# An audio tower on one core: both token parities in one instruction, fewer TensorE passes, transposed taps, and products of ones in TensorE's holes

## The chip, the core and the metric

The kernel runs on one core of a Trainium2 chip. A core has five engines that run in parallel and meet only in semaphores: PE (TensorE, matrix products into the PSUM memory), DVE (VectorE), ACT (ScalarE), POOL (GpSimd) and SP (SyncE, here the queue from which transfers are issued). PE loads a stationary operand (PEld, LDWEIGHTS) and streams a moving one past it. PSUM has 8 banks of 512 fp32 values in each of 128 partitions; SBUF is the working memory. The metric is device time in microseconds (us).

## The reference, cut to what matters

The input is `x` of shape (64, 250, 64), the output (64, 235, 64).

```python
w_eff = cos(phases) * w_real - sin(phases) * w_imag          # (64 out, 64 in, 16 taps)
h = conv1d_valid(x, w_eff)                                    # (64, 235, 64)
h = h + ssm(layernorm(h))                                     # sequences of length 1, 2 layers
h = h + moe(layernorm(h))

def ssm_block(x):                  # each layer, state 64, inner 128, with L = 1
    xs, gate = split(layernorm(x) @ in_w + in_b)
    xc = silu(xs * conv_w[last] + conv_b)
    dt, B, C = split(xc @ xproj_w)
    dt = softplus(dt @ dtproj_w + dtproj_b)
    y = dt * xc * sum(B * C) + D * xc          # h0 = 0, so A plays no part
    return (y * silu(gate)) @ out_w + out_b + x

def moe(x):                        # 8 experts, all computed, the best two weighed
    p = softmax(x @ gate_w + gate_b); cw = p where in top2(p) else 0
    return sum_e cw[e] * (gelu(x @ W1[e] + b1[e]) @ W2[e] + b2[e])
```

## The kernel before

The 64 batch rows are cut into 16 chunks of 4. Two neighbouring tokens (the two parities) lie in the two halves of the 128 partitions, 64 channels each, so a chunk is a tile of 128 x 472 (4 batch rows of 118 token pairs). Where a layer has 128 channels, each parity has a tile of 128 x 472 of its own: `xc`, `u0`, `ex`, `dt` and `gl` are 128 x 944, and `half(h)` picks a parity. The products of one parity fill one PSUM bank: `RING[l][0..1]` for layer l, `HID[0..1]` for the experts' hidden values, `HEAD` for convolution and first normalisation, `YB` for the sum over the experts.

A chunk passes these stages. `transpose_x` and `conv` (L939): nine products each of high x high, low x high and high x low parts, with which fp32 precision comes out of one-pass products (type F32R). `center` (L951), `ln_square`, `ln_variance` (L690), `ln_rows` on POOL (L435, the power -1/2), `ln_scale` (L705) and `turn` (L960) are a layer normalisation, done three times: before layer 0, layer 1 and the experts. `project_in` (L974), `silu_x` (L509), `silu_gate` (L515), `gated` on POOL (L445), `project_states` (L982), `states` (L521), `bc_product` (L728), `project_dt` (L988), `softplus_exp`, `clamp`, `softplus_ln`, `time_step` (L738), `spread_states` (L994, a product with a matrix of ones that sums the 64 states and spreads the sum), `by_state` (L744), `by_gate` (L750) and `project_out` (L1001, L1006) are a layer. `gate` (L1017), `gate_shift`, `gate_pick`, `gate_weigh`, `expert_weights` (L1024) and `weight_rows` (L819) give the weights of the experts; they go to DRAM and come back spread over 128 partitions as `cwb` (SP, eight transfers a chunk). For each expert e, `hidden` (L1042, six products), `gelu` (L548), `product` (L824) and `expert_out` (L1050) follow; there is one pair of banks `HID`, so `hidden(e+1)` waits for both `gelu`s of e. `expert_bias` (L1031) opens the sum, `expert_sum` and `tokens` (L1057) close it.

Products with F32R operands take one instruction; those with fp32 operands (L982, L988, L994, L1001, L1031, L1050) take two on the chip. Products with 64 rows (L974, L994, L1042) or 64 output columns (L982, L1001, L1050) use half of the array, and the other parity can have the other half.

The order of the work is written out by hand: each engine has a function `step` in which five chunks, c0 to c4, are at different stages, and `run_steps` calls it 20 times; for POOL and SP with other depths. Steps 5 to 15 are a loop (`Fori`), the rest is unrolled. In the timeline one period of the loop is one chunk.

Of the kernel before, what the change touches and what calls it, by code (L numbers as in the profile page):

```python
# [30 lines left out]
def audio_tower(nc, x, w_real, w_imag, phases, ln_w, ln_b, in_w, in_b, conv_w, conv_b, xproj_w,  # L31
# [23 lines left out]
    with ExitStack() as ctx:  # L55
# [7 lines left out]
        bank = [ctx.enter_context(nc.psum_tensor(f"bank{i}", [128, 512], F32)) for i in range(8)]  # L63
        HEAD = bank[0]
        RING = [[bank[1], bank[2]], [bank[3], bank[4]]]
        HID = [bank[5], bank[6]]
        YB = bank[7]
# [13 lines left out]
        wr_s = sb("wr_s", [COUT, CIN * K])  # L81
        wi_s = sb("wi_s", [COUT, CIN * K])
        ph = sb("ph", [COUT, 2, K])
        phk = sb("phk", [COUT, 2, K])
        cs = sb("cs", [COUT, 2, K])
        wk = sb("wk", [COUT, K + 3, CIN])
        wk2 = sb("wk2", [COUT, K, CIN])
# [15 lines left out]
        gwh = sb("gwh", [128, 2, E], F32R)  # L103
        gwl = sb("gwl", [128, 2, E], F32R)
        gbr = sb("gbr", [U, E])
# [5 lines left out]
        b2z = sb("b2z", [EP, 2, D])  # L111
# [26 lines left out]
        bcp = [sb(f"bcp{i}", [2 * DS, W]) for i in range(2)]  # L138

# [18 lines left out]
        cwt = sb("cwt", [U, NB, E])  # L158
        cwT = sb("cwT", [EP, W])
        cwb = sb("cwb", [128, E, 2, W])  # L160
# [5 lines left out]
        cw_dram = nc.dram_tensor("cw_rows", [EP, W], F32)  # L166
        cw_rows = cw_dram.rearrange("(p e) (a c) -> e a p c", e=E, a=1)


        conv_in = sem("conv_in")  # L170
# [9 lines left out]
        vcol_ready = sem("vcol_ready")  # L180
        wk_ready = sem("wk_ready")
        cwp_done = sem("cwp_done")
        xpT_done = sem("xpT_done")
# [3 lines left out]
        wk2_ready = sem("wk2_ready")  # L187
# [31 lines left out]
        bcp_ready = [sem(f"bcp_ready{i}") for i in range(2)]  # L219
        dt_done = [sem(f"dt_done{i}") for i in range(2)]  # L220
# [18 lines left out]
        cw_ready = sem("cw_ready")  # L239
        cwT_done = sem("cwT_done")  # L240
# [3 lines left out]
        experts_ready = sem("experts_ready")  # L244
        b2_done = sem("b2_done")
# [13 lines left out]
        def on(c, stage, *which):  # L259

            if c is not None:
                stage(*which, c)

# [4 lines left out]
        def angle(n):  # L268
            return cs[:, n, :].rearrange("o (k a) -> o k a", a=1).broadcast_to([COUT, K, CIN])

        def tap_banks():
            for b in range((JT + 3) // 4):
                j0, j1 = 4 * b, min(4 * b + 4, JT)
                yield b, slice(j0, j1), bank[1 + b][:, 0:(j1 - j0) * 128].rearrange("p (j m) -> p j m", m=128)

        def rows(p):
            return slice(p * D, (p + 1) * D)

# [12 lines left out]
        def run_steps(eng, step, depth):  # L291
            for t in range(depth + 1):
                step(*(t - k if t >= k else None for k in range(depth + 1)))
            with eng.Fori(1, NCH - depth) as i:
                step(*(i + depth - k for k in range(depth + 1)))
            for t in range(NCH, NCH + depth):
                step(*(t - k if t - k < NCH else None for k in range(depth + 1)))

        block = ctx.enter_context(nc.Block())

        conv_loads = [
            (ph[:, :, :], phases.rearrange("(a b k) -> a b k", a=1, b=1).broadcast_to([COUT, 2, K])),
            (wr_s[:, :], w_real.rearrange("o i k -> o (i k)")),
            (wi_s[:, :], w_imag.rearrange("o i k -> o (i k)")),
        ]
# [10 lines left out]
            (gbr[:, :], gate_b.rearrange("(a e) -> a e", a=1).broadcast_to([U, E])),  # L316
# [13 lines left out]
        for h in range(2):  # L330
            expert_zeroed.append((gwf[rows(h), h, :], gate_w))
            expert_zeroed.append((b2z[h * E:(h + 1) * E, h, :], b2))
        ALL_CONV = 16 * len(conv_loads)
        ALL_LAYER = 16 * len(layer_loads)
        ALL_EXPERT = 16 * (len(expert_loads) + len(expert_zeroed))


        @block.sync
        def _(sp):
# [3 lines left out]
            def load(c):  # L343
                if first(c):
                    return
                sp.wait_ge(xt_ready, c)
                sp.dma_start(xs[:, :, :], xv[:, bass.ds(c * G, G), :]).then_inc(s_x, 16)
# [13 lines left out]
            def cw_out(c):  # L361
                sp.wait_ge(cwT_ready, c + 1)
                sp.dma_start(cw_dram[:, :], cwT[:, :]).then_inc(cw_rows_in, 16)

            def cw_in(e, c):
                if e == 0:
                    sp.wait_ge(cw_rows_in, 16 * (c + 1))
                sp.dma_start(cwb[:, e, :, :], cw_rows[e].broadcast_to([128, 2, W])).then_inc(cwb_in[e], 16)
# [8 lines left out]
            def step(c0, c1, c2, c3, c4, c5, c6):  # L377
                on(c6, store)
                on(c4, keep_h2)
                on(c2, keep_c)  # L380
                on(c4, cw_out)
                on(c4, cw_in, 0)
                on(c4, cw_in, 1)
                on(c4, cw_in, 2)
                on(c0, load)
                on(c4, cw_in, 3)
# [5 lines left out]
            for dst, src in conv_loads:  # L392
                sp.dma_start(dst, src).then_inc(conv_in, 16)
# [746 lines left out]
```

## Time and profile before

| what | value |
|---|---|
| median of 3 runs | 779.74 us (778.3 to 780.62) |
| the profiled execution | 779.23 us |
| its span, first to last instruction | 777.4 us |
| PE / DVE / ACT / POOL busy | 702.1 / 579.6 / 479.5 / 214.2 us |
| TensorE's granted clock, mean | 0.968 of 2.4 GHz |
| DMA queues' share of 16 engines' span | 32% |

The profiled execution is 1.8 us longer than its span: that much lies outside the first and last instruction. The rows are those of this execution. "Busy" of a group of instructions is the time that they cover together; a matmul's own duration is longer than the distance from one to the next, as they are pipelined. "Idle before" is the engine's idle time ahead of a group, with what ended it behind the arrow.

### The profile page before, as it was taken

How to read it: one execution, taken by the hardware profiler on the slowest of the kernel's cores; microseconds unless marked ns; L12 is line 12 of the kernel's file. 1: busy time of each engine (PE TensorE's matmuls, PEld its weight loads, DVE VectorE, ACT ScalarE, POOL GpSimd, SP SyncE). 2: the span in 40 equal slices, each digit the busy share in tenths (PEclk: the TensorE clock that was granted, in tenths of full speed). 3: DMA queues.
4: the chain of work that ended last, by engine and by line, in shares of the span. 5: the costliest groups of instructions: out<-in, count | busy, mean ns of one | idle time of the engine just before them, and what ended most of it. 6: DMA issues, size and time to landing. Idle time of an engine off the chain costs nothing.

```text
span 777.4 us, 13476 instructions
## 1 busy us (share of the span) xinstructions
PE 702.1 (90%) x4017; PEld 412.5 (53%) x4017; DVE 579.6 (75%) x1134; ACT 479.5 (62%) x778; POOL 214.2 (28%) x167
## 2 busy tenths in 40 slices
PE   2685889999999999999999999999999999988866
PEld 1554455655655555655555555555555556454432
DVE  3234558889697887879797887878797887898644
ACT  2053547676667576667667666767667676776544
POOL 3113233324242331214242332313242322403100
PEclk9786989999999999999999999999999999999978
DMA  5000003325160705234160706143160706051633
GB/s 112 21 14 27 0 26 92 124 70 184 35 217 25 225 1 170 81 108 143 41 210 25 226 0 195 56 119 132 46 205 25 226 6 228 5 205 47 214 127 112
DMA packets 59520, 80.17 MB, mean 103 GB/s; under 512 B 5172, under 2 KB 59368, under 8 KB 59496
## 3 DMA queue, kind: packets, MB, share of 16 engines
q1 hardware_dynamic: 59496, 79.88, 32.0%
q8 instruction: 12, 0.20, 0.1%
q14 instruction: 12, 0.10, 0.0%
HBM read 67.80 MB, written 4.33 MB: 93 GB/s over the span
## 4 chain that ended last, share of the span: by engine, by line
PE 76%; issue 8%; DVE 7%; ACT 5%; POOL 3%; DMA 1%; ACTq 0%; SPq 0%; DVEq 0%; POOLq 0%
PE bank L1050 13%; PE bank L939 13%; PE bank L1042 12%; PE bank L974 6%; PE bank L988 6%; PE bank L982 6%; PE bank L951 5%; PE bank L1001 3%; ACT gl L548 2%; PE bank L1017 2%; POOL lnr L435 2%; PE bank L1031 2%; PE bank L960 2%; PE bank L1006 1%; DVE al L715 1%
## 5 line engine op out<-in xcount | busy, mean ns | idle before, releaser
L548 ACT ACTIVATE gl<-bank,vcol 128x472 f32<-128x472 f32 x256 | 154.9, 651 | 107.0 <-PE bank L1042 87.6
L824 DVE TENSOR_TENSOR gl<-gl,cwb 128x472 f32<-128x472 f32 x256 | 167.9, 684 | 18.6 <-DMA cwb<-cw_rows 12.6
L435 POOL TENSOR_TENSOR lnr<-lnve,nhalf 118x8 f32<-118x8 f32 x48 | 87.2, 1825 | 294.0 <-DVE lnve L699 244.4
L1050 PE MATMUL bank<-gl,w2s 128*64 128x472 f32 x512 | 126.2, 576 | 0.0
L445 POOL TENSOR_TENSOR u<-xc,u 128x472 f32<-128x472 f32 x64 | 74.3, 1189 | 185.7 <-ACT u L515 185.7
L1042 PE MATMUL bank<-ah,w1h 64*128 64x472 f32 x256 | 63.4, 491 | 21.9 <-ACT gl L548 18.9
L1042 PEld LDWEIGHTS bank<-ah,w1h 64*128 64x128 f32 x256 | 24.4, 187 | 84.4 <-ACT gl L548 63.8
L1050 PEld LDWEIGHTS bank<-gl,w2s 128*64 128x64 f32 x512 | 33.8, 136 | 58.6 <-issue 47.3
L515 ACT ACTIVATE u<-bank,bias_g 128x472 f32<-128x472 f32 x64 | 38.2, 651 | 34.4 <-PE bank L974 34.4
L744 DVE TENSOR_TENSOR dt<-bank,dt 128x472 f32<-128x472 f32 x64 | 40.0, 646 | 24.0 <-PE bank L994 21.9
L982 PE MATMUL bank<-xc,xpw 128*64 128x472 f32 x256 | 56.1, 560 | 0.9 <-ACT u L515 0.7
L988 PE MATMUL bank<-xc,wdt 128*128 128x472 f32 x128 | 55.8, 575 | 0.7 <-DVE bcp L728 0.7
L1042 PE MATMUL bank<-al,w1h 64*128 64x472 f32 x256 | 49.8, 382 | 0.0
L1042 PE MATMUL bank<-ah,w1l 64*128 64x472 f32 x256 | 49.7, 382 | 0.0
L526 ACT ACTIVATE ex<-bank,vcol 128x472 f32<-128x472 f32 x64 | 39.9, 648 | 13.7 <-PE bank L988 11.6
L738 DVE SCALAR_TENSOR_TENSOR dt<-bank,vcol,ex 128x472 f32<-128x472 f32 x64 | 42.2, 694 | 6.4 <-ACT ex L531 6.2
L509 ACT ACTIVATE xc<-bank,bias_x,vcol 128x472 f32<-128x472 f32 x64 | 44.0, 743 | 1.7 <-PE bank L974 1.0
L960 PE MATMUL bank<-ident,lna 118*128 118x118 f32 x192 | 29.7, 279 | 15.8 <-DVE lna L705 8.6
L750 DVE SCALAR_TENSOR_TENSOR dt<-dt,vcol,u 128x472 f32<-128x472 f32 x64 | 42.5, 704 | 0.1
L939 PE MATMUL bank<-xh,cwh 128*128 128x472 f32 x144 | 40.5, 432 | 1.4 <-DVE xl L678 1.4
L690 DVE TENSOR_REDUCE lnvar<-lnsq 118x8 f32<-118x512 f32 x48 | 32.6, 680 | 11.6 <-ACT lnsq L492 11.5
L548 ACT ACT_TABLE_LOAD x16 | 20.5, 1283 | 33.5 <-PE bank L1042 33.4
(137 smaller groups left out, 1312.5 us busy)
## 6 DMA issues: line engine op xcount, KB each, us to landing
cwb<-cw_rows SPq DMA_DIRECT2D x128, 472.0 KB, 7.7
xs<-in_x_dram SPq DMA_DIRECT2D x16, 250.0 KB
cfd<-cf SPq DMA_DIRECT2D x16, 236.0 KB, 2.2
h2d<-h SPq DMA_DIRECT2D x16, 236.0 KB, 2.3
out_dram<-acc SPq DMA_DIRECT2D x16, 234.0 KB
w1f<-in_L_ffn_W_dram SPq DMA_DIRECT2D x2, 256.0 KB
cw_rows<-cwT SPq DMA_DIRECT2D x16, 29.5 KB, 1.6
wr_s<-in_L_tok_w_real_dram SPq DMA_DIRECT2D x1, 256.0 KB, 4.2
```

What stands on the lines that cost most here:

```text
L435: pool.tensor_tensor(lnr[:, i, :], lnve[:, i, :], nhalf[:, :], ALU.pow).then_inc(ln_r[i], 1)
L445: pool.tensor_tensor(u0[l][:, half(h)], xc[l][:, half(h)], u0[l][:, half(h)], ALU.mult)\
L509: act.activation(xc[l][:, half(h)], RING[l][h][:, 0:W], ACT.Silu, bias=bias_x[:, l:l + 1], scale=tapw[:, l:l + 1]).then_inc(xc_ready[l], 1)
L548: act.activation(gl[e % NGL][:, half(h)], HID[h][:, 0:W], ACT.Gelu, bias=b1c[:, e:e + 1]).then_inc(gelu_done, 1)
L824: dve.tensor_tensor(gl[e % NGL][:, half(h)], gl[e % NGL][:, half(h)], cwb[:, e, h, :], ALU.mult)\
L939: mm = pe.matmul(HEAD[:, 0:W], w[:, j, :], v[:, :, j:j + U], start=(part == 0 and j == 0), stop=(part == 2 and j == JT - 1))
L960: mm = pe.transpose(lnbank(i)[:, cols(g)], lna[:, i, g * 128:(g + 1) * 128], ident[0:U, 0:U])
L974: mm = pe.matmul(RING[l][p][:, 0:W], w[rows(p), l, m * DI:(m + 1) * DI], v[l][rows(p), :], start=(n == 0), stop=(n == 2))
L982: mm = pe.matmul(RING[l][k][rows(h), 0:W], xpw[:, l, RK + k * DS:RK + (k + 1) * DS], xc[l][:, half(h)], start=True, stop=True)
L988: pe.matmul(RING[l][h][:, 0:W], wdt[:, l, :], xc[l][:, half(h)], start=True, stop=True)\
L1042: mm = pe.matmul(HID[p][:, 0:W], w[rows(p), e, :], v[2][rows(p), :], start=(n == 0), stop=(n == 2))
L1050: mm = pe.matmul(YB[rows(p), 0:W], w2s[:, e, :], gl[e % NGL][:, half(p)], start=False, stop=(e == E - 1))
```

## The change

- **Both parities in one instruction.** The two banks of a pair are now one PSUM tensor (`ring0`, `ring1`, `hid`). `silu_x`, `silu_gate`, `softplus_exp`, `softplus_ln`, `gelu` on ACT, `clamp`, `time_step`, `by_state`, `by_gate`, `product` on DVE and `gated` on POOL take 128 x 944 in place of two times 128 x 472: 8 gelus and 8 products in place of 16 each, and one in place of two of the others in each layer. `by_state` writes its result back into PSUM, from where `by_gate` reads it.
- **Fewer passes.** `spread_states` multiplies ones by a high and a low part (`bch`, made on ACT by `states_hi`, and `bcl`, made on POOL by `states_lo`), both F32R, accumulated. `expert_bias` is one F32R product over 48 rows with three parts in place of an fp32 one over 16; for it `expert_weights` transposes 80 columns in place of 16 and `weight_halves` copies 48 rows on ACT. `gate` takes 8 products of 32 columns in place of 12 of 16; `gate_shift` has one more instruction, `gate_weigh` three more.
- **Transposed taps.** The taps of the convolution are made on 128 partitions (9 taps in each half) by three DVE instructions of 128 x 576 in place of two on DVE and one on POOL of 64 x 1024. Each weight array is loaded twice, half of the loads on ACT's queue; the angles wait for the phases alone.
- **Products of ones.** `keep_warm` issues 128 x 128 fp32 products of a matrix of ones into a bank that is free (fp32, two instructions each): 24 at the very start, others between the stages of the first chunks and of the last three. The loop has none.
- **Order.** `step` and `run_steps` are gone: each engine's calls are written out one by one, with a loop over i = 3 to 6 only (4 periods). The split of the weights of layers and experts is cut in parts and moved. `cwb[e]` waits for the product e of the chunk before; the rows in DRAM have a place for each chunk.

```diff
-        bank = [ctx.enter_context(nc.psum_tensor(f"bank{i}", [128, 512], F32)) for i in range(8)]
+        def banks(name, n):
+            return ctx.enter_context(nc.psum_tensor(name, [128, n, 512], F32))
+        head, ring, hid, ysum = banks("head", 1), [banks("ring0", 2), banks("ring1", 2)], banks("hid", 2), banks("ysum", 1)
...
             def cw_in(e, c):
+                landed, free = held(16 * (c + 1)), held(2 * E * c - 2 * (E - 1 - e))
                 if e == 0:
-                    sp.wait_ge(cw_rows_in, 16 * (c + 1))
+                    sp.wait_ge(cw_rows_in, landed)
+                if not first(c):
+                    sp.wait_ge(prod_ready, free)
...
+            def states_lo(l, c):
+                pool.wait_ge(bch_ready[l], c + 1)
+                reuse(pool, spread_done[l], 2 * c)
+                pool.tensor_tensor(bcl[l][:, :], bcp[l][:, :], bch[l][:, :].bitcast(F32), ALU.subtract)\
+                    .then_inc(bcl_ready[l], 1)
...
-            def gelu(e, h, c):
-                act.wait_ge(hid_done, 2 * E * c + 2 * e + h + 1)
+            def gelu(e, c):
+                act.wait_ge(hid_done, 2 * E * c + 2 * e + 2)
                 if e >= NGL or not first(c):
                     act.wait_ge(y_done, E * c + (e - NGL + 1))
-                act.activation(gl[e % NGL][:, half(h)], HID[h][:, 0:W], ACT.Gelu,
-                               bias=b1c[:, e:e + 1]).then_inc(gelu_done, 1)
+                act.activation(both(gl[e % NGL]), hid[:, :, 0:W], ACT.Gelu, bias=b1c[:, e:e + 1]).then_inc(gelu_done, 2)
...
+            def tap_weights():
+                dve.wait_ge(sin_ready, 1)
+                dve.wait_ge(real_in, 16 * len(real_loads))
+                link(dve.tensor_tensor(wk[:, 1:KH + 1, :], by_tap(wr_s), angle(0), ALU.mult))
+                dve.wait_ge(imag_in, 16 * len(imag_loads))
+                link(dve.tensor_tensor(wk2[:, :, :], by_tap(wi_s), angle(1), ALU.mult))
...
-            def by_state(l, h, c):
-                dve.wait_ge(spread_done[l], 2 * c + h + 1)
-                dve.wait_ge(dt_ready[l], 2 * c + h + 1)
-                dve.tensor_tensor(dt[l][:, half(h)], RING[l][h][:, 0:W], dt[l][:, half(h)], ALU.mult)\
-                    .then_inc(dbc_ready[l], 1)
+            def by_state(l, c):
+                dve.wait_ge(spread_done[l], 2 * c + 2)
+                dve.wait_ge(dt_ready[l], 2 * c + 2)
+                dve.tensor_tensor(ring[l][:, :, 0:W], ring[l][:, :, 0:W], both(dt[l]), ALU.mult).then_inc(dbc_ready[l], 2)
...
+            def keep_warm(target, n):
+                for _ in range(n):
+                    pe.matmul(target[:, 256:256 + DI], ones[:, :], ones[:, :], start=True, stop=True)
+
+            keep_warm(YB, 24)
...
             def spread_states(l, h, c):
-                pe.wait_ge(bcp_ready[l], c + 1)
+                pe.wait_ge(bcl_ready[l], c + 1)
                 pe.wait_ge(dt_ready[l], 2 * c + h + 1)
-                pe.matmul(RING[l][h][:, 0:W], ones[rows(h), :], bcp[l][rows(h), :], start=True, stop=True)\
-                    .then_inc(spread_done[l], 1)
+                pe.matmul(RING[l][h][:, 0:W], onesr[rows(h), :], bch[l][rows(h), :], start=True, stop=False)
+                pe.matmul(RING[l][h][:, 0:W], onesr[rows(h), :], bcl[l][rows(h), :], start=False, stop=True)\
+                    .then_inc(spread_done[l], 1)
```

**PE, the start of the program.** Before, the first rows are the transposes of the taps (`wk`), of `x`, the first convolution and the layers' weights (`vrow`, `xpw`, `inw`, `dpw`), ahead of the centering (`cmat`):

```order
L898 MATMUL bank<-ident,wk 128x64 x18
L929 MATMUL bank<-ident,xs 128x125 x4
L939 MATMUL bank<-xh,cwh 128x472 x9
L939 MATMUL bank<-xh,cwl 128x472 x9
L939 MATMUL bank<-xl,cwh 128x472 x9
L905 MATMUL bank<-ident,vrow 128x26
L907 MATMUL bank<-ident,xpw 16x128 x2
L915 MATMUL bank<-vcol,inw 128x1 x4
L921 MATMUL bank<-dpw,xpT 128x128 x2
L951 MATMUL bank<-cmat,cf 118x128 x4
```

and now:

```order
L2027 MATMUL ysum<-ones 128x128 x24
L2040 MATMUL ring<-ident,wk 128x64 x8
L2071 MATMUL head<-ident,xs 128x125 x4
L2040 MATMUL ring<-ident,wk 128x64 x10
L2027 MATMUL ysum<-ones 128x128 x2
L2081 MATMUL head<-xh,cwh 128x472 x9
L2081 MATMUL head<-xh,cwl 128x472 x9
L2081 MATMUL head<-xl,cwh 128x472 x9
L2047 MATMUL hid<-ident,vrow 128x26
L2049 MATMUL hid<-ident,xpw 16x128 x2
L2091 MATMUL head<-cmat,cf 118x128 x4
L2027 MATMUL ysum<-ones 128x128 x7
```

Products of ones stand ahead of all, and the centering comes before `inw` and `dpw`.

**PE, the loop, from the low part of the convolution to the expert `hidden(1)`.** Before, with the loop's end inside (`cwt` are the experts' weights, `yh` the tokens' sum, `bcp` the product of the states):

```order
L939 MATMUL bank<-xh,cwl 128x472 x9
L1024 MATMUL bank<-ident,cwt 16x118 x4
L1057 MATMUL bank<-ident,yh 118x128 x4
L939 MATMUL bank<-xl,cwh 128x472 x9
L1042 MATMUL bank<-ah,w1h 128x472 x2
L1042 MATMUL bank<-ah,w1l 128x472 x2
L1042 MATMUL bank<-al,w1h 128x472 x2
L994 MATMUL bank<-bcp,ones 128x472 x4
```

and now, the end of the loop:

```order
L2168 MATMUL hid<-ident,cwq 80x118 x4
L2081 MATMUL head<-xh,cwl 128x472 x9
L2135 MATMUL ring<-bch,onesr 128x472
L2136 MATMUL ring<-bcl,onesr 128x472
L2186 MATMUL hid<-ah,w1h 128x472 x2
L2186 MATMUL hid<-ah,w1l 128x472 x2
L2186 MATMUL hid<-al,w1h 128x472 x2
```

and its start:

```order
L2135 MATMUL ring<-bch,onesr 128x472
L2136 MATMUL ring<-bcl,onesr 128x472
L2081 MATMUL head<-xl,cwh 128x472 x9
L2133 REGISTER_ALU
L2134 ISA
L2135 MATMUL ring<-bch,onesr 128x472
L2136 MATMUL ring<-bcl,onesr 128x472
L2183 ISA
L2186 MATMUL hid<-ah,w1h 128x472 x2
```

Before, four spreads of two instructions each stood between `hidden(0)` and `hidden(1)`; now nine products of the convolution and two spreads stand there, and the four spreads are apart from one another.

## Rows read from the trace of the kernel before

**Rows 1.** Three stretches of the span: length, each engine's busy time (instructions), clock, DMA

```profile
0.00:130.65 130.65, 90.28 (x442) 61.09 (x442) 59.46 (x123) 53.62 (x84) 34.68 (x44) 0.87 0.12 32
130.65:651.12 520.47, 506.38 (x2989) 298.91 (x2988) 429.22 (x831) 351.22 (x576) 157.11 (x108) 1.00 0.35 113
651.12:777.40 126.28, 105.41 (x590) 52.55 (x588) 90.93 (x182) 74.66 (x120) 22.41 (x15) 0.94 0.40 137
```

**Rows 2.** One period of the loop, same columns: PE, PEld, DVE, ACT, POOL

```profile
386.71:430.20 43.49, 42.24 (x251) 24.87 (x250) 35.71 (x69) 29.26 (x48) 13.09 (x9) 1.00 0.35 112
```

**Rows 3.** PE's timeline in one period: start, length, group [idle before]

```profile
411.43 2.22 PE L939 MATMUL bank<-xh,cwh 128*128 128x472 f32 x9
413.49 0.17 PE L1017 MATMUL bank<-gwh,ah 128*118 128x16 f32 x1
...
414.73 0.48 PE L974 MATMUL bank<-ah,inh 64*128 64x472 f32 x2
...
430.00 1.85 PE L994 MATMUL bank<-bcp,ones 64*128 64x472 f32 x8
432.80 0.48 PE L1042 MATMUL bank<-ah,w1h 64*128 64x472 f32 x2 [0.95 <-ACT gl L548]
...
434.71 1.05 PE L1031 MATMUL bank<-cwT,b2z 16*128 16x472 f32 x2
```

**Rows 4.** Groups by shape, ACT and DVE: count, busy us, mean ns of one

```profile
L475 ACT CAST cwh<-bank 128x512 fp32r<-128x512 f32 x2 | 1.2, 586 | 7.0 <-PE bank L898 7.0
L475 ACT CAST cwh<-bank 128x128 fp32r<-128x128 f32 x1 | 0.3, 272 | 0.0
L647 DVE TENSOR_TENSOR inl<-inf,inh 128x512 fp32r<-128x512 f32 x1 | 0.7, 693 | 0.0
L664 DVE TENSOR_TENSOR w1l<-w1f,w1h 128x1024 fp32r<-128x1024 f32 x1 | 1.2, 1224 | 0.0
```

**Rows 5.** Timelines in that period and at the end: POOL, DVE, ACT

```profile
416.46 4.64 POOL L445 TENSOR_TENSOR u<-xc,u 128x472 f32<-128x472 f32 x4 [11.27 <-ACT u L515]
416.90 0.84 DVE L796 TENSOR_TENSOR leq<-lg,lmx 118x64 f32<-118x64 f32 x1
743.26 0.23 DVE L796 TENSOR_TENSOR leq<-lg,lmx 118x64 f32<-118x64 f32 x1
756.47 1.21 DVE L824 TENSOR_TENSOR gl<-gl,cwb 128x472 f32<-128x472 f32 x2 [1.25 <-DMA cwb<-cw_rows]
768.96 1.20 ACT L548 ACTIVATE gl<-bank,vcol 128x472 f32<-128x472 f32 x2 [1.00 <-PE bank L1042]
```

**Rows 6.** Timeline of all engines, the first 31 us

```profile
6.94 0.17 DVE L618 TENSOR_SCALAR ph<-ph 64x16 f32<-64x16 f32 x1 [6.94 <-DMA wi_s<-in_L_tok_w_imag_dram]
8.59 3.92 POOL L429 TENSOR_TENSOR wk<-wi_s,cs 64x1024 f32<-64x1024 f32 x1 [5.41 <-ACT cs L472]
18.54 3.91 PE L939 MATMUL bank<-xh,cwh 128*128 128x472 f32 x9 [1.38 <-DVE xl L678]
27.00 0.24 PE L905 MATMUL bank<-ident,vrow 26*128 26x26 f32 x1
30.64 2.06 PE L951 MATMUL bank<-cmat,cf 128*118 128x128 f32 x8
```

**Rows 7.** Timeline of PE, the first chunk before layer 1

```profile
69.58 1.05 PE L960 MATMUL bank<-ident,lna 118*128 118x118 f32 x4 [5.22 <-DVE lna L705]
```

**Rows 8.** Timeline of PE in the last chunk

```profile
750.18 0.76 PE L1042 MATMUL bank<-ah,w1h 64*128 64x472 f32 x2 [1.22 <-ACT gl L548]
...
762.44 0.48 PE L1042 MATMUL bank<-ah,w1h 64*128 64x472 f32 x2 [1.29 <-ACT gl L548]
```

**Rows 9.** SP's timeline, and the transfers of `cwb`

```profile
427.77 0.35 SPq L363 DMA_DIRECT2D cw_rows<-cwT  x1
429.36 1.43 SPq L368 DMA_DIRECT2D cwb<-cw_rows  x3
...
DMA to landing us min/median/max: 5.0/7.7/10.3
```

More of the change, by code:

```diff
@@ new lines, in _ @@
+            turned_lo(2, 11)
+            head_lo(14)
+            product(5, 10)
+            gate_shift(11)
+            gate_pick(11)
+            product(6, 10)
+            product(7, 10)
+            gate_weigh(11)
+            bc_product(0, 13)
+            bc_product(1, 12)
+            clamp(0, 13)
+            expert_sum(10)
+            clamp(1, 12)
+            time_step(0, 13)
+            weight_rows(11)
+            time_step(1, 12)
+            by_state(0, 13)
+            by_gate(0, 13)
@@ new lines, in _ @@
+            turned_lo(1, 13)
+            gate_shift(12)
+            head_lo(15)
+            gate_pick(12)
+            gate_weigh(12)
+            product(6, 11)
+            product(7, 11)
+            weight_rows(12)
+            bc_product(0, 14)
+            bc_product(1, 13)
+            product(0, 12)
+            clamp(0, 14)
+            expert_sum(11)
+            clamp(1, 13)
+            time_step(0, 14)
+            time_step(1, 13)
+            by_state(0, 14)
+            by_gate(0, 14)
@@ new lines, in _ @@
+            gate_pick(13)
+            product(5, 12)
+            gate_weigh(13)
+            bc_product(0, 15)
+            bc_product(1, 14)
+            weight_rows(13)
+            product(6, 12)
+            clamp(0, 15)
+            product(7, 12)
+            expert_sum(12)
+            clamp(1, 14)
+            time_step(0, 15)
+            time_step(1, 14)
+            by_state(0, 15)
+            by_gate(0, 15)
+            product(0, 13)
+            by_state(1, 14)
+            by_gate(1, 14)
@@ new lines, in _ @@
+            clamp(1, 15)
+            weight_rows(14)
+            time_step(1, 15)
+            expert_sum(13)
+            product(0, 14)
+            by_state(1, 15)
+            by_gate(1, 15)
+            second_out(15)
+            product(1, 14)
+            product(2, 14)
+            ln_variance(2, 15)
+            product(3, 14)
+            ln_scale(2, 15)
+            turned_lo(2, 15)
+            product(4, 14)
+            gate_shift(15)
+            gate_pick(15)
+            gate_weigh(15)
@@ L1037, in hidden @@
                     pe.wait_ge(cwT_ready, c + 1)
+                    pe.wait_ge(cwH_ready, c + 1)
                 if e:
@@ new lines, in _ @@
+            conv(1, 13)
+            expert_weights(10)
+            conv(2, 13)
+            hidden(0, 10)
+            spread_states(0, 0, 12)
+            spread_states(0, 1, 12)
+            expert_out(7, 9)
+            hidden(1, 10)
+            center(0, 13)
+            tokens(9)
+            hidden(2, 10)
+            spread_states(1, 0, 11)
+            spread_states(1, 1, 11)
+            project_out(0, 12)
+            hidden(3, 10)
+            center(1, 12)
+            expert_bias(10)
@@ new lines, in _ @@
+            expert_out(5, 13)
+            keep_warm(HEAD, 1)
+            expert_weights(14)
+            keep_warm(HEAD, 3)
+            hidden(0, 14)
+            expert_out(6, 13)
+            expert_out(7, 13)
+            keep_warm(HEAD, 2)
+            hidden(1, 14)
+            spread_states(1, 0, 15)
+            tokens(13)
+            spread_states(1, 1, 15)
+            hidden(2, 14)
+            expert_bias(14)
+            expert_out(0, 14)
+            hidden(3, 14)
+            project_out(1, 15)
```

2299 lines of the change are left out of this document (1966 added, 333 removed).

## The prediction

> **What bounds the kernel now.** First the three stretches [rows 1]. The marks are the centering of chunk 3 (130.65 us) and of chunk 15 (651.12 us), so twelve periods lie between them: 520.5 / 12 = 43.4 us each. There PE is busy 506.4 of 520.5 us at full clock, DVE 82%, ACT 67%, POOL 30%: PE's work is the bound, and only 1.2 us a period are idle. In the first 130.65 us PE is busy 90.3 us and its clock is at 0.87, in the last 126.3 us 105.4 us and 0.94. So 61 of PE's 75 idle us lie outside the steady part, and there the bound is the chain of one or two chunks through all engines, made longer by the low clock. A clock of 0.87 and 0.94 between the two levels of 1.2 and 2.4 GHz is 34 and 15 us at the low one. Then one period [rows 2]: PE 42.24 of 43.49 us. In PE's timeline [rows 3] the reader is to see which groups of that period the change touches, and the one large wait, 0.95 us before `hidden(1)`, which is held by the gelu of `hidden(0)`, itself behind a table load.
>
> I argue in three terms: fill, twelve periods, drain.
>
> **The period, PE.** `gate` takes 12 products from 413.49 to 414.73, 1.24 us or 0.103 each [rows 3]; eight cost 0.83 if 32 columns are as cheap as 16 (at the convolution's pace of 0.25 us for 472 columns, 32 would be 0.02 us, so it is not columns that set the 0.103): -0.4 us; bound above: no gain. `expert_bias` takes 1.05 us as two fp32 instructions; one F32R product of 472 columns costs what a convolution product does, 2.22 / 9 = 0.25 us or less: -0.8. `spread_states`: eight instructions take 1.85 us, since two parities share the array. The new form is again eight instructions, each at the convolution's pace. Alone they cost 8 x 0.22 = 1.8 us, side by side 0.9; in the loop the four spreads are apart, so I take -0.1 (bounds -0.9 and +0.2). Together -1.3 us of PE work. The wait of 0.95 us: from the end of `hidden(0)` PE had the four spreads, 1.85 us, while ACT needed a table load and two gelus. Now two spreads and nine products of the convolution stand there, 0.45 + 1.97 + 0.45 = 2.9 us, and the gelu of both parities is shorter. ACT's cost per column from two casts [rows 4]: (586 - 272) / 384 = 0.82 ns, so 944 columns of gelu cost 651 + 472 x 0.82 = 1.04 us against 1.20 for a pair [rows 5]. I let both waits of the period go (-1.2), and put 0.5 us for new ones: `hidden(0)` now waits also for the copy of 48 rows on ACT, `spread_states` for a cast on ACT and a subtraction on POOL. Sum: 43.4 - 1.3 - 1.2 + 0.5 = 41.4 us. Bounds: 40.4 (spreads in pairs, no new waits) and 42.6 (only the passes' gain, with 0.5 of waits exchanged).
>
> **The other engines in the period.** Merging on DVE brings little. 1024 columns take 1224 ns and 512 take 693 [rows 4], 1.037 ns a column, so 944 take 693 + 432 x 1.037 = 1.14 us; a pair takes 1.21 [rows 5], since the second starts before the first has ended. 16 merges save 1.1 us, and the four new gate instructions of 0.23 cost 0.9: DVE stays at 35.5 us. It is in a period of 41.4 us 86% full, still below PE. That `by_state` writes to PSUM has no row; I take it at the cost of a read from there, and if it cost half more, two instructions would add 1.1 us to DVE, hidden. By the Trainium skill, "VectorE: DVE Perf Modes", section "The TRN2 errata", an fp32 tensor_tensor takes (N + 151) cycles at 0.96 GHz: 1.14 us for 944, as the two rows give; what would be saved by counting the fixed part of each instruction in full, 0.16 us a merge, is not there in a row of pairs. ACT: 16 merges x 0.16 = -2.6, the new copies 3 x 0.55 = +1.6: 28.3. POOL: 4.64 us for four `gated` stay about that, two subtractions of 1.2 are added: 15.5.
>
> **DVE and POOL.** L796 takes 0.84 us while POOL works on `u` (416.46 to 421.1) and 0.23 us at the end of the kernel, where POOL is idle [rows 5]. Four instructions of `gate_pick` are so held in each period, about 3 us. In the new order `gated` of layer 1 comes first and needs `silu_gate`s of twice the size, so a POOL instruction is 2.3 us long and can hold DVE for that long at once; DVE has 6 us of slack, and the place where it would hurt is `gate_weigh` before `expert_weights`. I count nothing. The Trainium skill's "SBUF — State Buffer", in the section on the two sides of the memory, calls the pair of ports that DVE and GpSimd share an exclusive lock, taken by a DVE instruction with two SBUF inputs while a GpSimd one reads SBUF. By it all 2.4 us of new POOL work could land on DVE, 38 us in a period of 41.4, which leaves the sum as it is.
>
> **The fill**, to the centering of chunk 3, 130.65 us. (1) The taps: DVE waits for all weights until 6.94 us, and POOL's product of 3.92 us ends at 12.5 [rows 6]. Now three DVE instructions of 576 columns stand there, 1.8 us by the 1.037 ns a column of rows 4; two of them read with a stride, which those rows do not have, so I take 2.8 (bound 3.6). Twice the bytes are loaded, over two queues: ready near 10 us where POOL's end and DVE's last 1.2 us [rows 4] made 13.7. The 24 products of ones ahead are in the way if the clock is low: 48 instructions of 0.11 us at full clock are 5 us, at the low one 11, which ends near 14. I take -3. (2) The first convolution runs at 3.91 for nine products where 2.22 is full clock: -2. (3) Between the convolution's end (27.0) and the centering (30.64) stood the layers' weights: -3. (4) `turn` of layer 1 waits 5.22 us [rows 7] behind DVE's split of the experts' weights, of which one part takes 1.22 us [rows 4]; the split is now later: -3. (5) 34 us at the low clock, of which some 60% is work in the chain: 10 us lost; the products of ones and shorter gaps give half back beyond (2): -4. (6) Merged instructions and lighter products in three chunks: -4. Sum -19, so near 112 us. Bounds: -9 (3 and 4, half of the rest) and -25.
>
> **The drain**, from the centering of chunk 15, 126.3 us. Chunks 13 and 14 have the period's lighter work and less wait: 2 x 2. In the last chunk the experts follow each other at (762.44 - 750.18) / 4 = 3.07 us at the low clock [rows 8]: `hidden` 1.3, gelus 1.20, two handoffs. At full clock with a merged gelu: 0.85 + 1.04 + 0.4 = 2.3. Five of the eight are at the low clock: -4. Table load, gate chain and the last transfers stay. Waits on the gelus of chunk 14: -2. Work moved up or down across the mark: -2. Sum -12; bounds -5 and -17.
>
> **The sum.** Span 777.4 - 19 - 12 x 2.0 - 12 = 722.4; with 1.8 us outside it 724. The profiled execution (779.23) lies 0.5 us under the median of the runs, so no correction is due.
>
> **Rivals.** (A) *Only the passes count.* Merged instructions hold a bank pair until both parities are done: PE cannot start on the first half. What it gains in work it loses partly in waits, the period is 42.5, the fill gives 9 us and the drain 7: 777.4 - 11 - 9 - 7 + 1.8 = 752, with a spread of 742 to 760. For it: 0.95 us of wait came from just this coupling of ACT and PE [rows 3]; the fill rests on many small terms. Against: in the timeline PE's `hidden(e+1)` waits for both gelus already. (B) *Better than the sum.* The unrolled periods have their spreads in pairs, the clock stays at full level from the first convolution on, and the period is 40.4: 777.4 - 36 - 23 - 15 + 1.8 = 705. Against: that takes every bound at its good end. (C) *The merging does nothing.* If a 944-column instruction over two banks cost ACT twice 0.65, the gelu would be 1.30 in place of 1.04: with other work between two `hidden`s hardly a loss in the period, 2 us in the drain: 728, inside my forecast. (D) *Slower than before: the experts' weights come late.* `product(0)` now stands right behind `by_gate` of layer 1, some 5.3 us after the weights are ready, and in DVE's queue ahead of `by_state` and `by_gate` of layer 0, for which `project_out(0)` waits. Between the write to DRAM at 427.77 and the first three loads at 429.36 lie 1.6 us, a load lands in 5.0 us at best and 7.7 in the median [rows 9]: 1.6 + 5.0 = 6.6 us, so DVE waits 1.3 us in each period; `project_out` has about 1.5 us of slack, so nothing is lost. At 7.7 us PE loses 2.5 a period, 12 x 2.5 = 30: 754. It decides against the change only when the wait on PE is over 55 / 12 = 4.6 us, a landing of 10 us or more in every period (the longest is 10.3): 780 to 790. The unrolled code is no rival: rows of the unrolled first and last chunks show no gap that a loop's rows lack.
>
> **How the numbers follow.** Forecast 0.58 (713 to 737), A 0.25, B 0.12, D 0.03 beyond the old time, and 0.02 for sums that end near it. The predicted time is the forecast's, 724. The range takes the forecast and most of A, and half of the way to B: 707 to 750. Faster by over 0.3% (some 2.3 us, about what a measurement of this kernel can tell from no change) 0.95, within it 0.02, slower 0.03.
>
> **What would show it.** Period: the distance from one `tokens` to the next in the loop, 41.4, PE busy near 41 of it. The bias as one instruction of 0.25 us; eight gate products within 0.85 us; no wait of PE ahead of `hidden(1)`; gelu at 1.04 us and product at 1.14; L796's answer at 0.23 us or held for 2 us. Fill: the centering of chunk 0 near 21 us (30.64 before), of chunk 3 near 112; clock above 0.93 there. Last chunk: 2.3 us an expert. Wrong: a period above 42.6 or below 40.4; DVE waiting for `cwb` in each period over 2 us with PE behind it; PE idle ahead of the spreads, which would be the new chain over ACT and POOL.

## The result

The changed kernel takes 771.13 us (median; 767.98 to 774.41), the kernel before 779.75: a ratio of 0.9893, 95% interval 0.9862 to 0.9924. It is 1.1% faster, and 47 us slower than forecast (724, range 707 to 750). The sign held; the size did not, in each of the three terms of the sum.

The three stretches of the profiled execution (770.24 us, span 768.4), the marks at the same instructions as in [rows 1] (columns: length, busy time and instructions of PE, PE's weight loads, DVE, ACT, POOL, then the clock, the DMA share and GB/s):

```profile
0.00:122.05 122.05, 106.00 (x627) 77.38 (x627) 56.52 (x117) 53.62 (x69) 37.16 (x44) 0.96 0.22 55
122.05:634.86 512.81, 491.64 (x2909) 287.11 (x2908) 396.09 (x683) 338.79 (x420) 191.30 (x108) 0.99 0.36 112
634.86:768.40 133.54, 120.50 (x735) 66.67 (x734) 89.36 (x150) 74.06 (x85) 29.30 (x16) 0.98 0.40 125
```

The fill gave 8.6 us where 19 were forecast, the twelve periods 7.7 in place of 24 (42.7 us each, not 41.4), and the drain took 7.3 more where 12 less were forecast. Periods and drain are to be read together: the centering of chunk 15 stands 7.3 us earlier against the rest of the work than it did, which moves 7.3 us from one to the other. From the centering of chunk 3 to the tokens of chunk 12 it is 552.7 us, where it was 553.1. PE's 718.1 busy us (the sum of its three entries) hold 49.9 us of products of ones, by their two groups (182 of them 27.1 us, 148 in the drain 22.8), so its real work fell from 702 to 668 us, by 34. The time fell by 9: the rest went into holes, filled with ones or idle, of 100 us in place of 75.

One period of the loop, to be held against [rows 2]:

```profile
300.00:342.33 42.33, 40.69 (x246) 24.06 (x244) 32.43 (x58) 28.21 (x35) 15.90 (x9) 1.00 0.34 115
```

PE's work is 40.69 us where it was 42.24, as the lighter products promised. But 1.64 us are idle where 1.25 were. The timeline of PE in that period shows them, and the lighter products ([idle before <-releaser] at the end of a row):

```profile
305.05 0.62 PE L2100 MATMUL ring<-ident,lna 118*128 118x118 f32 x4 [0.98 <-DVE lna L1419]
...
309.66 0.28 PE L2159 MATMUL hid<-gwc,ah 128*118 128x32 f32 x1
...
310.51 0.65 PE L2071 MATMUL head<-ident,xs 125*128 125x125 f32 x4
...
326.06 0.45 PE L2135 MATMUL ring<-bch,onesr 64*128 64x472 f32 x1 [0.17 <-DVE dt L1451]
...
332.29 0.47 PE L2175 MATMUL ysum<-cwH,b2r 48*128 48x472 f32 x1
```

The eight gate products take 0.85 us, the bias one instruction beside `hidden(2)`. The wait ahead of `hidden(1)` of [rows 3] is gone; a wait of 0.98 us ahead of the turn of layer 1 has taken its place, behind POOL's two powers and DVE's scaling.

The start (timelines of ACT's DMA issues, DVE, PE; compare [rows 6]; the 48 rows of PE are the 24 products of ones):

```profile
2.29 1.27 ACTq L759 DMA_DIRECT2D wi_s<-in_L_tok_w_imag_dram  x2
13.24 1.11 DVE L1330 TENSOR_TENSOR wk<-wi_s,cs 128x576 f32<-128x576 f32 x1 [3.40 <-DMA wi_s<-in_L_tok_w_imag_dram]
14.39 0.76 DVE L1331 TENSOR_TENSOR wk<-wk 128x576 f32<-128x576 f32 x1
2.24 7.67 PE L2027 MATMUL ysum<-ones 128*128 128x128 f32 x48 [2.24 <-POOL ident L595]
15.30 1.08 PE L2040 MATMUL ring<-ident,wk 64*128 64x64 f32 x8 [5.38 <-DVE wk L1331]
```

The taps are ready at 15.15 us. Before, POOL ended at 12.5 [rows 6] and DVE's last step ended at 13.84. The arithmetic was faster, as forecast; the second half of the imaginary weights lands 10.2 us after its issue.

### The profile page after: what moved, and what is told of

Read it like the earlier page. It is cut to its first block and busy times, and to the rows that moved or that the text cites. A ratio compares the mean times of both kernels' runs of the same rounds, so it can differ in the third digit from the quotient of the medians.

```text
span 768.4 us, 12485 instructions
## 1 busy us (share of the span) xinstructions
PE 718.1 (93%) x4267; PEld 431.2 (56%) x4267; DVE 542.0 (71%) x948; ACT 466.5 (61%) x574; POOL 257.8 (34%) x167
## 5 line engine op out<-in xcount | busy, mean ns | idle before, releaser
L849 ACT ACTIVATE gl<-hid,vcol 128x944 f32<-128x944 f32 x128 | 134.2, 1048 | 96.1 <-PE hid L2186 72.7
L1545 DVE TENSOR_TENSOR gl<-gl,cwb 128x944 f32<-128x944 f32 x128 | 148.9, 1179 | 46.6 <-DMA cwb<-cw_rows 30.0
L2194 PE MATMUL ysum<-gl,w2s 128*64 128x472 f32 x512 | 125.0, 585 | 2.4 <-DVE gl L1545 2.3
L619 POOL TENSOR_TENSOR u<-xc,u 128x944 f32<-128x944 f32 x32 | 73.0, 2296 | 123.8 <-ACT u L808 123.8
L624 POOL TENSOR_TENSOR bcl<-bcp,bch 128x472 fp32r<-128x472 f32 x32 | 41.2, 1298 | 141.7 <-ACT bch L837 141.7
L2186 PE MATMUL hid<-ah,w1h 64*128 64x472 f32 x256 | 67.0, 474 | 7.4 <-ACT gl L849 3.9
L2129 PE MATMUL ring<-xc,wdt 128*128 128x472 f32 x128 | 57.4, 576 | 0.0
L2123 PE MATMUL ring<-xc,xpw 128*64 128x472 f32 x256 | 55.5, 566 | 0.1
L2186 PE MATMUL hid<-al,w1h 64*128 64x472 f32 x256 | 53.8, 378 | 0.0
L2186 PE MATMUL hid<-ah,w1l 64*128 64x472 f32 x256 | 53.5, 376 | 0.0
L1404 DVE TENSOR_REDUCE lnvar<-lnsq 118x8 f32<-118x512 f32 x48 | 32.6, 680 | 19.0 <-ACT lnsq L785 18.6
L818 ACT ACTIVATE ex<-ring,vcol 128x944 f32<-128x944 f32 x32 | 32.4, 1046 | 18.1 <-issue 16.5
```

The lines of the kernel that those rows point to most:

```text
L619: pool.tensor_tensor(u0[l][:, :], xc[l][:, :], u0[l][:, :], ALU.mult).then_inc(u0_ready[l], 2)
L624: pool.tensor_tensor(bcl[l][:, :], bcp[l][:, :], bch[l][:, :].bitcast(F32), ALU.subtract)\
L849: act.activation(both(gl[e % NGL]), hid[:, :, 0:W], ACT.Gelu, bias=b1c[:, e:e + 1]).then_inc(gelu_done, 2)
L1545: dve.tensor_tensor(both(gl[e % NGL]), both(gl[e % NGL]), cwb[:, e, :, :], ALU.mult).then_inc(prod_ready, 2)
L2123: mm = pe.matmul(RING[l][k][rows(h), 0:W], xpw[:, l, RK + k * DS:RK + (k + 1) * DS], xc[l][:, half(h)], start=True, stop=True)
L2129: pe.matmul(RING[l][h][:, 0:W], wdt[:, l, :], xc[l][:, half(h)], start=True, stop=True)\
```

## The experiments

They ran in two rounds: the first four against 778.79 us for the kernel before, the next four against 779.93. A difference between runs of two rounds is uncertain by some 1 us.

**1. `loop_to_10`.** The loop runs for eight chunk steps on all five engines; the four steps that stood written out behind it are gone.

```diff
-            with pe.Fori(3, 7) as i:
+            with pe.Fori(3, 11) as i:
...
-            spread_states(1, 1, 8)
-            expert_bias(7)
...
```

> The changed kernel with its loop run for eight chunk steps in place of four: the four steps written out behind the loop (centering of chunk 10 at 415.65 us to that of chunk 14 at 591.75, 176.1 us) are replaced by the loop's own order. Theory 1, the order of the written-out steps costs what the twelve periods should have given (a gelu placed behind four silus, 6.4 us of DVE idle ahead of its product): four periods of 42.1 us, 168.4, so 7 to 8 us less than 771.1, about 763.5. Theory 2, the lost time lies in merged instructions or late experts' weights that every period has: 770 to 772.

763.55 us (762.98 to 765.49), ratio 0.9807, interval 0.9782 to 0.9831. Theory 1 has the time; experiment 2 shows that the order accounts for less than half of it. The changed kernel's own trace shows what the written-out order does in one of its steps. ACT's timeline:

```profile
524.59 2.17 ACT L802 ACTIVATE xc<-ring,bias_x,vcol 128x944 f32<-128x944 f32 x2
526.81 2.07 ACT L808 ACTIVATE u<-ring,bias_g 128x944 f32<-128x944 f32 x2
528.89 1.28 ACT L849 ACT_TABLE_LOAD   x1
530.19 1.05 ACT L849 ACTIVATE gl<-hid,vcol 128x944 f32<-128x944 f32 x1
531.13 1.00 ACT L813 COPY bm<-ring 128x472 f32<-128x472 f32 x2
532.15 1.28 ACT L1138 ACT_TABLE_LOAD   x1
```

and DVE's:

```profile
531.33 1.14 DVE L1545 TENSOR_TENSOR gl<-gl,cwb 128x944 f32<-128x944 f32 x1 [6.37 <-issue]
```

The gelu of expert 7 stands behind four silus; its `hidden` was done at 520.8. That costs a table load more and holds DVE's queue for 6.4 us, gate chain and all. `<-issue` says that the profile found no releaser; here the reader finds it by the end of the gelu, 531.24. I first took such rows for the fetching of written-out code.

**2. `all_unrolled`.** The loop's four steps are written out too, in the same order.

```diff
-            with pe.Fori(3, 7) as i:
-                spread_states(1, 1, i + 1)
+            spread_states(1, 1, 4)
...
```

> The changed kernel with the loop's four steps written out too, in the very order of the loop; nothing else differs. Theory 1, written-out code costs nothing by itself: 771 within 1.5 us, and the distance between centerings 6 to 9 stays at 42.1 us. Rival, code that is fetched for the first time holds the engines (the rows of ACT and DVE show idle time ahead of which no releaser is found, the kernel before shows none over 0.6 us): four more periods become 43 us and more, 774 to 780.

766.22 us (764.66 to 768.21), ratio 0.9845, interval 0.9822 to 0.9868. The rival is out: more written-out code is not slower. It is even 5 us faster than the changed kernel, with the same instructions in the same order, which neither theory said. The stretch from the centering of chunk 10 to that of chunk 14 parts the two causes. The changed kernel, this one, and the loop's order of experiment 1:

```profile
415.65:591.75 176.10, 166.90 (x963) 96.28 (x961) 137.28 (x227) 111.30 (x139) 64.66 (x36) 0.96 0.35 105
414.08:586.72 172.64, 161.43 (x964) 93.47 (x962) 136.84 (x227) 111.41 (x139) 64.62 (x36) 1.00 0.35 108
415.28:585.12 169.84, 161.21 (x969) 95.23 (x969) 127.80 (x226) 110.53 (x139) 63.63 (x36) 1.00 0.34 115
```

At full clock the written-out order costs 2.8 us against the loop's (172.64, 169.84). The other 3.5 us of the changed kernel's 6.3 come at a clock of 0.96, with the order the same. In the step of experiment 1 PE's clock reads 0.91 in the changed kernel's trace (501.70 to 550.90 us, 49.2 us long) and 1.00 here (45.5 us), with idle stretches of PE at the same three places (1.9, 1.0 and 2.1 us there, 1.2, 0.9 and 2.1 here). Why the clock falls in one and not in the other, and whether leaving the loop there has a part in it, stays open.

**3. `before_passes`.** The kernel before with the lighter products alone (`gate`, `expert_weights`, `expert_bias`, `spread_states`, `gate_shift` and `gate_weigh` as in the changed kernel), in its own order. The diff shows where their copies and subtractions stand.

```diff
+                on(c1, states_hi, 0)
+                on(c2, states_hi, 1)
                 on(c1, softplus_ln, 0, 0)
...
                 on(c2, softplus_ln, 1, 1)
+                on(c3, weight_halves)
...
+                on(c1, states_lo, 0)
+                on(c2, states_lo, 1)
                 on(c0, ln_rows, 0)
...
```

> The kernel before with the lighter products alone: gate in eight products, bias as one F32R product of 48 rows, spreads as two F32R products each, with their copies on ACT and the subtraction on POOL; loop, order, start and instruction sizes as before. PE's work falls by 1.3 to 1.5 us a period. Theory 1 (PE is the bound and its work is what counts): the period falls from 43.5 to 42.0 to 42.3, the time to 757 to 763. Rival (the added handoffs, copy of 48 rows and subtraction on POOL, become waits): 768 to 780.

798.33 us, 2.4% slower than before (1.0244, interval 1.0223 to 1.0265). Theory 1 is wrong by 38 us, and the rival's range was still too low. The stretch between the marks of [rows 1] in this kernel:

```profile
133.55:664.28 530.73, 495.15 (x2930) 297.03 (x2928) 460.65 (x879) 368.10 (x612) 186.07 (x132) 0.99 0.35 110
```

PE's work fell by (506.38 - 495.15) / 12 = 0.94 us a period; the period rose from 43.4 to 44.2. PE's timeline tells where:

```profile
438.39 0.48 PE L1093 MATMUL bank<-ah,w1h 64*128 64x472 f32 x2 [1.25 <-ACT cwH L561]
...
441.92 0.48 PE L1093 MATMUL bank<-ah,w1h 64*128 64x472 f32 x2 [1.49 <-ACT gl L578]
```

`hidden(0)` now waits for ACT's copy of 48 rows, and `hidden(1)`, behind table load and gelu, waits 1.49 us where it waited 0.95: the spreads that stood between the two are shorter, so the same chain through ACT is met earlier. 1.8 us of new waits against 0.9 of work. The twelve periods are 10.3 of some 20 us lost; the fill is 2.9 us longer, and the drain 6.9, at a clock of 0.88 where it was 0.94 [rows 1].

**4. `before_both`.** The lighter products and the merged instructions, in the order of before (`act.activation(both(gl[e % NGL]), hid[:, :, 0:W], ...)` and its like, time steps and spreads pairwise by layer).

> The kernel before with the lighter products and with both parities in one instruction on ACT, DVE and POOL, in the order of before: no products of ones, no new taps, no written-out steps. Theory 1 (merging gives little where PE bounds, and holds PE a little longer where a whole pair must be done): within 3 us of the run with the lighter products alone. Rival (merging is what shortens the chain of the first and last chunks): 5 to 10 us below it. If merging costs a wait in every period: 5 us and more above it.

802.31 us, ratio 1.0298, interval 1.0275 to 1.0321: merging adds 4.0 us. That lies between the cases; it is no gain. It does not lie in the periods, which are shorter than in experiment 3 (43.8 us, 44.2 there):

```profile
134.20:660.19 525.99, 492.53 (x2931) 286.71 (x2929) 427.92 (x684) 334.15 (x420) 177.38 (x108) 0.99 0.36 111
```

The drain is 6.6 us longer than in experiment 3, the fill 0.7. In the order of before, then, merging costs at the end and gains a little in between.

**5. `no_ones_loop_to_10`.** Experiment 1 without the products of ones.

```diff
             def keep_warm(target, n):
-                for _ in range(n):
+                for _ in range(0):
```

> The changed kernel with the loop run to chunk step 10 (763.55 us) and without the products of ones. Theory 1, the ones only hold the clock in fill and drain: the low stretches come back (52 us at the low clock before, some 25 us now); half of them lie in the chain, so 10 us more, 771 to 777. Rival, the ones are in the way of real products as often as they help (they take 50 us of PE): 761 to 766.

780.03 us, against 763.55 with them: 16.5 us, more than theory 1 had, and as much as lay between that kernel and before. The three stretches without them:

```profile
0.00:131.74 131.74, 95.62 (x445) 61.66 (x445) 56.48 (x117) 53.72 (x69) 37.12 (x44) 0.84 0.22 53
131.74:639.16 507.42, 486.31 (x2909) 286.52 (x2907) 388.07 (x683) 337.87 (x419) 190.22 (x108) 1.00 0.34 113
639.16:778.50 139.34, 110.84 (x587) 54.02 (x586) 89.05 (x150) 74.16 (x85) 29.29 (x16) 0.88 0.37 120
```

The clock falls to 0.84 in the fill and 0.88 in the drain; the fill is 9.8 us longer, the drain 5.7, the middle 0.9. The first centering stands at 28.05 us without ones and at 28.07 with them: the 24 ahead of the taps bring nothing, and what the ones bring to the fill comes after it.

**6. `halves_loop_to_10`.** Experiment 1 with every merged instruction split in two at its place, for example:

```diff
             def silu_x(l, c):
-                act.wait_ge(xs_done[l], 2 * c + 2)
...
-                act.activation(both(xc[l]), ring[l][:, :, 0:W], ACT.Silu, ...).then_inc(xc_ready[l], 2)
+                for h in range(2):
+                    act.wait_ge(xs_done[l], 2 * c + h + 1)
...
+                    act.activation(xc[l][:, half(h)], RING[l][h][:, 0:W], ACT.Silu, ...).then_inc(xc_ready[l], 1)
```

> The changed kernel with the loop run to chunk step 10, and every instruction over both parities split again into two of 472 columns at the same place, each with its own wait and signal (ACT, DVE and POOL; gelu, silu, exp, ln, clamp, time step, by_state, by_gate, product, gated). Theory 1, merging itself brings a saving of 0.16 us an instruction on ACT and 0.07 on DVE, which PE hides in the period: 763.55 to 768, most of it in fill and drain. Rival, the merged form costs handoffs (1.0 to 1.3 us ahead of the second input projection in the first chunks): 755 to 762.

751.72 us (751.2 to 754.8), ratio 0.9641, interval 0.9606 to 0.9677: 11.8 us less than with merged instructions, below even the rival's range, and the best kernel of this study. The edit for which the change was named costs time. The stretches:

```profile
0.00:117.25 117.25, 104.86 (x626) 76.78 (x626) 60.02 (x136) 56.57 (x91) 37.63 (x49) 0.96 0.23 57
117.25:615.92 498.67, 486.93 (x2909) 286.36 (x2908) 406.45 (x873) 367.01 (x610) 182.25 (x132) 1.00 0.35 115
615.92:749.40 133.48, 119.92 (x735) 67.74 (x734) 90.64 (x197) 80.23 (x128) 29.12 (x19) 0.99 0.39 125
```

ACT works 38 us more in all (503.8, 465.7 in experiment 1) and the kernel is faster: the fill by 4.7 us, the periods by 0.65 us each (42.21 to 41.56). The first place where the two differ is the first silu. ACT in experiment 1:

```profile
35.87 0.55 ACT L707 CAST ah<-head 128x472 fp32r<-128x472 f32 x1 [6.05 <-PE head L1740]
38.25 1.28 ACT L714 ACT_TABLE_LOAD   x1 [1.83 <-PE ring L1755]
39.54 1.14 ACT L714 ACTIVATE xc<-ring,bias_x,vcol 128x944 f32<-128x944 f32 x1
```

and with halves:

```profile
35.58 0.55 ACT L708 CAST ah<-head 128x472 fp32r<-128x472 f32 x1 [6.06 <-PE head L1756]
36.15 1.28 ACT L717 ACT_TABLE_LOAD   x1
37.87 1.38 ACT L717 ACTIVATE xc<-ring,bias_x,vcol 128x472 f32<-128x472 f32 x2 [0.44 <-PE ring L1771]
```

With halves the table is loaded while PE still works; merged, the load begins when PE is done. PE's wait ahead of the second input projection is 1.32 us merged and 0.18 with halves. It is so at all 17 loads ahead of a silu, by the groups of both kernels (count | busy us, mean ns | idle us just before, releasers), merged:

```profile
L714 ACT ACT_TABLE_LOAD x17 | 21.8, 1283 | 18.4 <-issue 11.7 <-PE ring L1755 6.7
```

halves:

```profile
L717 ACT ACT_TABLE_LOAD x17 | 21.8, 1283 | 0.3
```

The records of the two traces say why. With halves, as in the kernel before, each silu has a wait on the semaphore that PE raises behind its products, and the load ahead of it has none to sit out. Merged, the silus have no wait of their own, and the load is held until PE is done. It is not a matter of every load: the one ahead of the gelu of expert 0 begins behind PE in both kernels (idle 1.56 us merged, 1.41 with halves, in the loop).

The Trainium skill, "ScalarE: Activation LUTs", section "What ACT_TABLE_LOAD costs", gives a load as 1283 ns with a drain of 1380 ns on top. The 1283 ns are in both rows. The drain is not: in the loop with halves a gelu pair ends at 298.04 us and the load begins at 298.05.

How much of the 11.8 us is the table load, how much the pair that must be whole, and how much lies on DVE and POOL, no run separates. PE's waits say where they are felt. From 28 to 122 us PE waits 3.9 us for a silu merged, in three waits of 1.3, and 0.6 with halves: 3.3 of the fill's 4.7 us. In the loop PE waits for no silu in either kernel; there the wait ahead of the turn of layer 1, behind POOL and DVE, falls from 0.98 to 0.43 us, and the one of 0.17 ahead of the spreads goes. So the table load can explain most of the gain in the fill, and not that of the loop.

**7. `tuned`.** Three edits on experiment 1.

```diff
-            keep_warm(YB, 24)
+            keep_warm(YB, 46)
...
             load(0)
+            sp.wait_ge(imag_in, 16 * len(imag_loads))
             load_layers()
...
-                turn(1, i + 2)
                 hidden(7, i)
+                turn(1, i + 2)
```

> Three edits on the kernel with the loop run to chunk step 10: hidden(7) ahead of the turn of layer 1 in the loop (PE waits 0.98 us there for DVE and POOL in every period), 46 products of ones ahead of the taps in place of 24, and the layers' weights on SP held until the imaginary taps have landed (they land at 13.2 us, while 19 other loads are issued). Theory 1: 0.5 to 0.8 us less in each of eight periods (4 to 6 us), first centering at 25 in place of 28.2 us, in all 755 to 759. Rival, the wait only moves to the next product, and the layers' weights come late in their turn: 762 to 766.

757.23 us (757.02 to 758.81), ratio 0.9708, interval 0.9676 to 0.9740, 6.3 us less than experiment 1: theory 1 in time, and in place for the most part. The changed kernel's start (to the first centering, and from there to that of chunk 3):

```profile
15.00:28.21 13.21, 12.67 (x57) 10.42 (x57) 2.41 (x5) 2.47 (x5) 0.00 (x0) 0.67 0.36 82
28.21:122.05 93.84, 85.66 (x523) 59.48 (x523) 49.91 (x100) 49.65 (x62) 34.86 (x21) 1.00 0.15 41
```

and that of this kernel:

```profile
15.00:23.95 8.95, 8.70 (x50) 6.90 (x49) 2.10 (x4) 2.46 (x5) 0.00 (x0) 1.00 0.44 113
23.95:117.79 93.84, 85.65 (x522) 59.45 (x522) 49.88 (x100) 49.68 (x62) 34.83 (x21) 1.00 0.18 46
```

The first 24 products of ones end at 9.9 us, PE idles until 15.3, and the clock is at 0.67 when the convolution comes. With 46 it stays at 1.00, and the taps come 1.2 us earlier by the edit of the loads; no run separates the two. The 4.1 us against experiment 1 all arrive; the rest of the fill is the same to 0.01 us. In the loop the period falls from 42.1 to 41.5: the turn's wait goes, and 0.3 to 0.5 us come back ahead of other `hidden`s. But the twelve periods together gain only 1.5 us (505.0, 506.5 in experiment 1): 2.4 us are lost again in the first step behind the loop, 45.6 us long where it was 43.2.

**8. `before_no_bias`.** Experiment 3 without the new bias, so without the copy of 48 rows.

> The kernel before with the lighter gate and spreads, bias as two fp32 products of 16 rows as before, so that no copy of 48 rows stands on ACT ahead of hidden(0). Theory 1, that copy (hidden(0) waits 1.25 us for it and hidden(1) 1.5 us for the gelu behind its table load, in each period) is what made the lighter products cost 19.5 us in the order of before: 776 to 783 here. Rival, the spreads' new chain over ACT and POOL costs it: 790 to 800.

Inconclusive as a time: 799.12 to 825.32 us, with a mean clock from 0.936 down to 0.898. Its trace, the slowest of the four, says more. One period early in it, one later, and for comparison a period of experiment 3 at full clock:

```profile
171.26:214.52 43.26, 41.27 (x248) 24.34 (x246) 38.38 (x74) 30.31 (x51) 15.82 (x11) 1.00 0.39 119
305.62:353.43 47.81, 45.81 (x248) 26.87 (x246) 37.00 (x71) 30.34 (x50) 15.70 (x11) 0.89 0.33 102
176.06:220.05 43.99, 41.00 (x246) 24.47 (x244) 39.40 (x76) 30.69 (x52) 15.49 (x11) 1.00 0.36 115
```

At full clock the period without the copy is 43.26 us, 0.7 below experiment 3 and no longer than before (43.4). `hidden(0)` waits no more; `hidden(1)` waits 1.67 us for its gelu in place of 1.49. From 257 us on the clock falls to its low level for 10 us in every period, always just behind that wait, and each period is 47.8 us. The same wait stands in the periods ahead of that, at full clock; what starts it, and whether it is the kernel's own, stays open. So in a period at full clock this one trace speaks for theory 1, the copy; that the time of the whole kernel comes back without it, no run shows.

## Why the prediction was wrong

**The steady term** (forecast 12 x 2.0 us, measured 7.7 in all by the centerings) failed in its step "I let both waits of the period go (-1.2), and put 0.5 us for new ones". The work in the step before it was right: gate -0.4, bias -0.8, spreads about -0.1 gave -1.3, measured -1.5 in the loop. The waits became 1.64 us, not 0.5; with that the loop stands at 42.3, 0.9 above the forecast 41.4, or some 11 us in twelve. Experiment 3 shows that waits on a chain through ACT grow by what PE's work between its ends shrinks, so a saving in PE's work and the removal of a wait can't both be counted for the same place. The second miss is in the closing sentence on rivals, "The unrolled code is no rival". As code it is none (experiment 2). The four steps behind the loop took 6.3 us more than the loop's order takes: 2.8 by the order, as a gelu behind four silus, and 3.5 with a clock that the prediction held to be full in every period.

**Merging.** The durations were right: gelu 1.05 (forecast 1.04), product 1.14 us where nothing blocks it (1.14), DVE less busy than I had said. The step "Merged instructions and lighter products in three chunks: -4" had the wrong sign for its first half. The parts together cost 11.8 us (experiment 6) where I counted them as a gain in fill and drain. Rival A came nearest: it held that merged instructions keep PE from starting on a first half. It too put their cost under the gain in work, at 752; and its mechanism lacks the table load that waits with the silu, which stands in none of my rows.

**The fill** (forecast -19, measured -8.6). Pieces 1 to 3, before the first centering, were to give 8 us and gave 2.4 (28.21 for 30.64; "near 21" does not even follow from them, 22.6 does). Piece 1 failed on the landing: I put "ready near 10 us", having priced the second set of bytes at nothing. The last half landed at 13.2 and the taps were ready at 15.15, 1.3 us later than before in place of 3 earlier. Piece 2 failed with it, since the ones ended at 9.9 us: I had looked at whether 24 of them would be in the way, not whether they reached. The first nine products of the convolution took 3.89 us, 3.91 before. Piece 3 held: from the convolution's end to the centering it is 0.8 us, 3.6 before. Pieces 4 to 6 (-11) gave 6.2; the split of the experts' weights no longer holds a turn, the clock is 1.00 after the first centering, and what is missing, 4.8 us, is about what halves give back (4.7 us, experiment 6).

**The drain** (forecast -12, measured +7.3). One term was right: in the last chunk a gelu follows another by 2.2 us (forecast 2.3; [rows 8] 3.07), at full clock, and the ones hold the clock there (experiment 5: 5.7 us in the drain). The step "Work moved up or down across the mark: -2" was mis-sized and of the wrong sign: by itself it is the whole +7.3. The centering of chunk 15 now stands 39.9 us ahead of the tokens of chunk 12, where it stood 32.6. From those tokens to the end it is 93.7 us in both kernels. So the last chunk's gain is spent again between the tokens of chunk 12 and those of chunk 14 (73.2 us, before 62.7). What holds those chunks, no run tried. So the whole -12 of the forecast is missing, even where the mark plays no part.

**D, weights late.** DVE waits 1.8 to 3.0 us in each period for `cwb` (2.9 to 3.5 with halves), above the 2 us that I had named, but with no wait of PE behind it. The mechanism is there and costs nothing, as its sum said.

The changed kernel, then: without ones and with the longer loop it equals the kernel before (780.03 against 779.93, experiment 5), and that holds a merging which costs 11.8 us. The ones give 16.5; the written-out steps take 7.6, of which some 3 are their order and the rest goes with a low clock that one of two kernels with this order shows.

## What to carry to other kernels

Where an engine feeds another through one bank pair, merging two instructions saved 0.16 us on ACT here and made the next engine wait for both halves; look in the trace at which instruction is held, above all where a table load lies ahead. Work saved on the busiest engine came back as a wait where it stood between the two ends of a chain through another engine; what goes there instead has to be part of the same edit. And products that keep the clock up must reach to the first real one: 24 that ended 5 us early were worth nothing to the convolution; 46, with taps that came 1.2 us earlier, gave 4.1 us. A change of order is to be judged with the granted clock beside it: of 6.3 us that looked like the price of an order, 3.5 went with the clock.

Not tried: experiments 6 and 7 together, merged instructions on one engine alone, and a table load by hand ahead of a merged silu.

## What was not expected of the hardware

A table load can be held along with the function behind it: 18.4 us of idle ahead of 17 loads, 0.3 us where it is not. PE did nothing from 9.9 to 15.3 us, and the granted clock reads 0.50, the lower of its two levels, from 15.3 to 23.2 us, with PE busy all the while, and 1.00 from 24.5. In the trace of experiment 8 two periods with the same wait of 1.7 us of PE ran at 1.00 and 0.89, 43.3 and 47.8 us long. And the same instructions in the same order ran one step once at a clock of 0.91 and once at 1.00, 49.2 and 45.5 us long.
